# ScalarE issues the DMAs of a scan in a graph layer, and SyncE fetches one gathered set in 64

### Which function is being tuned?

```python
def _L2_gnn_ref(x, W, b, edge_index):
    src, dst = (edge_index[0], edge_index[1])
    x_i = x[dst]
    x_j = x[src]
    feat = jnp.concatenate([x_i, x_j - x_i], axis=-1)
    msg = feat @ W.T + b
    out = jax.ops.segment_max(msg, dst, num_segments=x.shape[0])
    return jnp.where(jnp.isfinite(out), out, 0.0)
...
x = _layernorm(x + _L0_gnn_ref(...))   # two sage convolutions: sums over edges
x = _layernorm(x + _L1_gnn_ref(...))   # gin: sums over edges
x = _layernorm(x + _L2_gnn_ref(x, L2_gnn_W, L2_gnn_b, edge_index))   # maxima over edges
x = _layernorm(x + _L3_gnn_ref(...))   # attention: weighted sums over edges
```

### Which lines change?

The pass EDGE joins the passes in which SP fetches one set in 64 row by row. The stores of the maxima and the loads of the scan's first operand, which SP issued, are issued by ACT behind its copy of a chunk; the store of a chunk follows its own copy, and the operand is loaded two chunks ahead. POOL gathers 7 sets in place of 8 in each eighth chunk. PE reads the last set of that chunk from the slot beside the ring, and a small host-made array holds the node numbers of these sets.

```diff
--- before.py
+++ after.py
@@ -54,7 +54,7 @@
 
 SAGE1, SAGE2, GIN, EDGE, GAT = range(5)
 
-HELPED = (SAGE1, SAGE2, GIN, GAT)
+HELPED = (SAGE1, SAGE2, GIN, EDGE, GAT)
 PAIR = 2 * RING
 PAIRS = LAPS // 2
 HELP_SLOT = RING * J
@@ -381,7 +381,7 @@
                 sp.sem_inc(S["chunks_here"], 1)
 
             def stage_help(q, m):
-                frm = A["help_src"]
+                frm = A["help_src_halves"] if q == EDGE else A["help_src"]
                 if q == GAT:
                     frm = col_dram[0:PAIRS * PAIR * CHUNK].rearrange("(m i p j) -> m i p j", i=PAIR, p=P, j=J
                                                                      )[:, PAIR - 1, :, J - 1]
@@ -474,45 +474,36 @@
 
             first_idx(EDGE)
 
-            def load_starts(a, c):
-                sp.dma_start(starts_b[:, a, :], starts_dram.rearrange("(c e) -> c e", e=CHUNK)
-                             [ds(c, 1), :].rearrange("o e -> (o e)").partition_broadcast(P)
-                             ).then_inc(starts_here[a], 16)
-
-            def store_max(r, c):
-                for h in range(HALVES):
-                    at = r * J + h * Q
-                    sp.dma_start(max_rows.rearrange("(c h p q) f -> c h p q f", h=HALVES, p=P, q=Q)[ds(c, 1), h, :, :, :]
-                                 .rearrange("o p q f -> p (o q) f"),
-                                 ring[:, at:at + Q, 0:D]).then_inc(row_stored[r], 16)
-
-            def edge_chunk(c, lap, r, first=False, refill=True):
-
-                announce(EDGE, r, lap)
+            def edge_chunk(c, m, i, slot=None, refill=True, more=True):
+
+                lap, r = 2 * m + i // RING, i % RING
+                helped = slot is not None
+                if helped and i == PAIR - 1:
+                    sp.wait_ge(S["helped"], 16 * P * m + 16 * P * (HELPED.index(EDGE) * PAIRS + 1))
+                    settle(sp)
+                announce(EDGE, r, lap, pair=(m, i // RING) if helped else None)
                 if refill:
                     stage_idx(EDGE, r, c + RING)
-                if not first or r >= 1:
-                    sp.wait_ge(S["scanned"], c)
+                if not helped:
+                    return
+                if i == 0:
+                    sp.wait_ge(S["help_here"], 16 * m + 16 * (HELPED.index(EDGE) * PAIRS + 1))
                     settle(sp)
-                if refill or r < RING - 1:
-                    load_starts((r + 1) % 2, c + 1)
-                if not first or r >= 2:
-                    sp.wait_ge(S["back_copied"], c - 1)
-                    settle(sp)
-                    store_max((r - 2) % RING, c - 2)
-
-            sp.wait_ge(S["hot_free"], 1)
-            load_starts(0, 0)
+                if i < len(HELP_BATCHES):
+                    help_rows(EDGE, m, slot, sum(HELP_BATCHES[:i]), HELP_BATCHES[i])
+                if i == len(HELP_BATCHES) - 1 and more:
+                    stage_help(EDGE, m + 1)
+
+            stage_help(EDGE, 0)
+            for c in range(2 * PAIR):
+                edge_chunk(c, c // PAIR, c % PAIR, slot=c // PAIR)
+            with sp.Fori(1, PAIRS // 2 - 1) as n:
+                for i in range(2 * PAIR):
+                    edge_chunk(n * (2 * PAIR) + i, 2 * n + i // PAIR, i % PAIR, slot=i // PAIR)
+            for c in range((PAIRS - 2) * PAIR, PAIRS * PAIR):
+                edge_chunk(c, c // PAIR, c % PAIR, slot=c // PAIR % 2, more=c // PAIR < PAIRS - 1)
             for r in range(RING):
-                edge_chunk(r, 0, r, first=True)
-            with sp.Fori(1, LAPS - 1) as lap:
-                for r in range(RING):
-                    edge_chunk(lap * RING + r, lap, r)
-            for r in range(RING):
-                edge_chunk(CHUNKS - RING + r, LAPS - 1, r, refill=False)
-            for c in (CHUNKS - 2, CHUNKS - 1):
-                sp.wait_ge(S["back_copied"], c + 1)
-                store_max(c % RING, c)
+                edge_chunk(CHUNKS - RING + r, PAIRS, r, refill=False)
 
             for r in range(RING):
                 sp.wait_ge(row_stored[r], 16 * HALVES * LAPS)
@@ -820,8 +811,11 @@
             def rows_turn(c, r):
                 pe.wait_ge(S["chunks_here"], c + (EDGE * CHUNKS + 1))
                 for j in range(J):
+                    place = r * J + j
+                    if j == J - 1 and c % PAIR == PAIR - 1:
+                        place = HELP_SLOT + c // PAIR % 2
                     last = turn(ps[:, 2 * (r % 2) + j // Q, :].rearrange("f (p q) -> f q p", q=Q)[:, j % Q, :],
-                                ring[:, r * J + j, 0:D])
+                                ring[:, place, 0:D])
                 last.then_inc(S["rows_turned"], 1)
 
             def back_turn(c, r):
@@ -1053,6 +1047,20 @@
                     chain.leave((GROUPS - 1) // 2)
                 use(GROUPS - 1, 0)
 
+            def load_starts(a, c):
+                act.dma_start(starts_b[:, a, :], starts_dram.rearrange("(c e) -> c e", e=CHUNK)
+                              [ds(c, 1), :].rearrange("o e -> (o e)").partition_broadcast(P)
+                              ).then_inc(starts_here[a], 16)
+
+            def store_max(c, r):
+                act.wait_ge(S["back_copied"], c + 1)
+                settle(act)
+                for h in range(HALVES):
+                    at = r * J + h * Q
+                    act.dma_start(max_rows.rearrange("(c h p q) f -> c h p q f", h=HALVES, p=P, q=Q)[ds(c, 1), h, :, :, :]
+                                  .rearrange("o p q f -> p (o q) f"),
+                                  ring[:, at:at + Q, 0:D]).then_inc(row_stored[r], 16)
+
             def back_copy(c, r):
                 act.wait_ge(S["back_turned"], c + 1)
                 nc.scalar.copy(ring[:, r * J:(r + 1) * J, 0:D],
@@ -1067,16 +1075,23 @@
                                      bias=mv[:, ds(b, 1), 1:2].rearrange("p o t -> p (o t)"),
                                      scale=rstd[:, ds(b, 1)]).then_inc(S["x2_out"], 1)
 
-            def back_lap(lap):
+            def back_lap(lap, last=False):
                 for r in range(RING):
                     back_copy(lap * RING + r, r)
+                    if not last or r < RING - 2:
+                        load_starts(r % 2, lap * RING + (r + 2))
                     if r % 2 == 0:
                         x2_block(lap * (RING // 2) + r // 2)
+                    store_max(lap * RING + r, r)
 
             act.wait_ge(S["z_stats_out"], 1)
+            act.wait_ge(S["hot_free"], 1)
+            for a in range(2):
+                load_starts(a, a)
             back_lap(0)
-            with act.Fori(1, LAPS) as lap:
+            with act.Fori(1, LAPS - 1) as lap:
                 back_lap(lap)
+            back_lap(LAPS - 1, last=True)
             root()
 
             def use_gat(g, half):
@@ -1778,6 +1793,8 @@
         "src": np.concatenate([src, pad]),
         "help_src": np.ascontiguousarray(
             placed(np.concatenate([src, pad])).reshape(CHUNKS, P, J)[PAIR - 1::PAIR, :, J - 1]),
+        "help_src_halves": np.ascontiguousarray(
+            np.concatenate([src, pad]).reshape(CHUNKS, HALVES, P, Q)[PAIR - 1::PAIR, HALVES - 1, :, Q - 1]),
         "src_placed": placed(np.concatenate([src, pad])),
         "dst_placed": placed(np.concatenate([dst, pad])),
         "dst_before": np.concatenate([np.full(1, -1, dst.dtype), dst, pad]),
```

### Where does the old version spend its time?

How to read it: one execution, slowest core, us unless ns; L and a number is a source line. 1 busy time by engine, 2 the same in 40 slices (tenths; PEclk the granted TensorE clock), 3 DMA queues, 4 the chain that set the end, 5 groups by cost and what they waited for, 6 DMA issues and landing times.

```text
span 10180.4 us, 162961 instructions
## 1 busy us (share of the span) xinstructions
PE 5159.9 (51%) x25833; PEld 4737.6 (47%) x25834; DVE 4116.5 (40%) x6764; ACT 1689.6 (17%) x4546; POOL 7397.5 (73%) x7825
## 2 busy tenths in 40 slices
PE   4444566644445665444455553333333156656666
PEld 4444455544444554444444443333333145555555
DVE  4555522322222443222223332222222566666777
ACT  0111111100000110000000121111111034434455
POOL 7777777777777776777777637777777557777776
PEclk7776677666667777666677756666565566666666
DMA  4222222222222222222222125555555242222232
GB/s 97 55 55 55 58 65 65 58 54 54 54 54 56 65 65 54 54 54 54 54 55 55 47 76 134 131 133 131 133 131 133 70 64 55 55 55 55 55 66 61
DMA packets 840202, 732.06 MB, mean 72 GB/s; under 512 B 398892, under 2 KB 688683, under 8 KB 839243
## 3 DMA queue, kind: packets, MB, share of 16 engines
q0 software_dynamic: 250176, 514.44, 20.8%
q1 hardware_dynamic: 509568, 168.25, 7.2%
q10 hardware_dynamic: 79794, 42.71, 1.4%
HBM read 587.72 MB, written 137.01 MB: 71 GB/s over the span
## 4 chain that ended last, share of the span: by engine, by line
POOL 40%; issue 25%; SPq 15%; DMA 7%; DVE 4%; PE 4%; POOLq 2%; ACT 1%; DVEq 1%; ACTq 0%
POOL ring L558 40%; SPq L398 10%; PE ps L628 4%; DMA ring<-z_rows,idx_ring 4%; SPq L394 2%; POOLq L578 2%; DVE onehot L1216 1%; DVE work L1277 1%; SPq L485 1%; SPq L370 1%; SPq L366 1%; DMA ring<-x_rows,idx_ring 1%; SPq L478 1%; DMA ring<-h_rows,idx_ring 1%; DMA ring<-in_x,idx_ring 0%
## 5 line engine op out<-in xcount | busy, mean ns | idle before, releaser
L628 PE MATMUL ps<-ring,onehot 128*128 x18880 | 3711.1, 379 | 3269.3 <-SPq L381 2659.0
L628 PEld LDWEIGHTS ps<-ring,onehot 128*128 128x128 f32 x18880 | 3494.7, 287 | 3462.9 <-issue 3462.5
L558 POOL DMA_INDIRECT ring<-z_rows,idx_ring x1564 | 1475.5, 943 | 661.6 <-issue 475.5
L558 POOL DMA_INDIRECT ring<-wh_rows,idx_ring x1539 | 1453.4, 944 | 580.6 <-issue 454.0
L558 POOL DMA_INDIRECT ring<-x_rows,idx_ring x1539 | 1451.8, 943 | 489.9 <-issue 464.2
L558 POOL DMA_INDIRECT ring<-h_rows,idx_ring x1539 | 1452.1, 944 | 486.2 <-issue 462.6
L558 POOL DMA_INDIRECT ring<-in_x,idx_ring x1539 | 1458.5, 948 | 470.6 <-issue 463.2
L1216 DVE SCALAR_TENSOR_TENSOR onehot<-key,first_node,ps 128x1024 f32<-128x1024 f32 x1180 | 1509.2, 1279 | 690.9 <-issue 666.7
L1228 DVE TENSOR_TENSOR acc<-acc,ps 128x129 f32 x1178 | 337.6, 287 | 3133.0 <-PE ps L628 3076.4
L1677 DVE TENSOR_TENSOR_SCAN work<-onehot,work,ps 128x1024 f32<-128x1024 bf16 x195 | 457.7, 2347 | 1447.0 <-PE ps L631 1447.0
L631 PE MATMUL ps<-ident,ring 128*128 128x128 f32 x1568 | 385.9, 428 | 1200.8 <-SPq L381 1200.8
(11 more groups left out here) (181 smaller groups left out, 3347.7 us busy)
## 6 DMA issues: line engine op xcount, KB each, us to landing
max_rows<-ring SPq DMA_DIRECT2D x392, 256.0 KB, 3.9
onehot<-starts_dram SPq DMA_DIRECT2D x196, 256.0 KB, 3.7
ring<-in_x SPq DMA_DIRECT2D x3072, 0.5 KB
ring<-h_rows SPq DMA_DIRECT2D x3072, 0.5 KB
ring<-x_rows SPq DMA_DIRECT2D x3072, 0.5 KB
ring<-wh_rows SPq DMA_DIRECT2D x3072, 0.5 KB
ring<-z_rows,idx_ring POOLq DMA_INDIRECT x1564
ring<-in_x,idx_ring POOLq DMA_INDIRECT x1539
```

Of the source, the lines that this page charges most:

```text
L558: pool.indirect_dma_start(ring[:, r * J + j, 0:cols], None, table[q], bass.IndirectOffsetOnAxis(idx_ring[:, r, j:j + 1], 0)).then_inc(gath ...
L628: return nc.tensor.matmul(o, lhsT, rhs, start=start, stop=stop)
```

### How long did it take before?

| | before |
|---|---|
| median of 3 runs | 10201.47 us |
| the profiled execution, its own time | 10182.15 us |
| its span | 10180.4 us |
| granted TensorE clock, mean | 0.663 |
| POOL busy | 7397.5 us (73%) |
| PE / DVE / ACT busy | 5159.9 / 4116.5 / 1689.6 us |
| gathers from `z_rows` (EDGE), first and last start | 5995.9 to 7946.8 us |
| mean DMA rate in that stretch, by slices | 131 to 134 GB/s, 5 tenths busy |
| shares of the chain that ended last | POOL 40%, issue 25%, SPq 15%, DMA 7%, DVE 4%, PE 4% |

### What happened to the run time?

About level: a run takes 0.35% less time than it did.

The kernel takes 10168.15 us (median of 5 runs, 10154.66 to 10168.33) against 10201.15 us for the kernel before, timed beside it (median of 5, 10198.35 to 10201.78). The ratio is 0.9965, with a 95% interval of 0.9951 to 0.998. That is 33.0 us less. In both kernels the profiled execution is shorter than the timed ones, so the two traces differ by a little less: spans of 10180.4 and 10152.9 us, 27.5 us apart.

What follows compares the result with a forecast made beforehand. The prediction took POOL's gathers to set the pace in the layer of maxima, with the added work beside the path: 10201.5 - 24 x 1.247 (29.9) = 10171.6 us, predicted as 10172 us, range 10164 to 10215 us.

Steps and rivals of the forecast that it cites:

- The sum: Whole kernel: 10201.5 us less 24 dropped POOL gathers in the layer of maxima at 1.247 us, 29.9 us, gives 10171.6 us.
- ACT has room for three DMA issues in a chunk: Layer of maxima, ACT: three DMA issues join a 1.02 us copy and fit in 8.51 us of idle time.
- The ring slots come free in time for POOL: Layer of maxima: slots free earlier or about as early; SP's announcements up to 3 us late, some 4 us still in hand.
- The way to the other side: Layer of maxima: ACT's 256 KB transfers delay SP's rows 2.5 us a chunk, some 190 us slower; slower by over 0.2%: 0.16.

### Why was the prediction right?

**Main cause.** POOL sets the pace of the layer of maxima, and the change takes 24 of its 1564 gathers away. Each costs 1.247 us (0.943 us of work and about 0.3 us to the next), 29.9 us in all; the layer's stretch in the trace shrank from 1965.75 to 1935.8 us, by 29.9 us. With the row fetches and all else of the change in place, but POOL gathering these sets as well, the kernel took 10189.85 us beside 10192.0 us for the kernel before (ratio 0.9998, interval 0.9989 to 1.0007), and the gain was gone.

**The sum: the time before less these 24 gathers, 10171.6 us.** The measured time is 10168.15 us, 33.0 us less than before where 29.9 were forecast. Timed once more beside each other, on the chip of the experiments, the two kernels differed by 31.5 us, with an interval of the ratio (0.9958 to 0.9982) that spans about 18 to 43 us. What is over 29.9 us is not resolved, and no part of the change could be shown to give it: with only the loads and stores moved to ScalarE (ACT) the ratio was 0.9999.

**ACT has room for three DMA issues in a chunk.** Right. They took it 0.34 us for the load, during the copy of 1.01 us, and 1.27 us for the two stores, within the 9.4 us that stand as idle ahead of the next copy.

**The ring slots come free in time for POOL, with some 4 us in hand at the latest, no later than before.** Right, with a little less in hand. The announcements that SyncE (SP) makes of gathered chunks fall behind over five chunks of 20 rows: they come 10.5 to 10.8 us apart where a chunk of gathers takes 10.0, and the fifth came 53.2 us behind the one that began the round in place of 49.9, 3.3 us late. At the latest chunk the last store had landed 3.2 us before the gather into its slots; over the 24 rounds the median there was 3.2 us and the least 2.2 us. The forecast's 4 us was an estimate without a sum. In the kernel before the median over all chunks was 2.4 us and the least 1.3 us, so the earlier stores more than made up for SP's lateness. POOL's longest gap for a store was the 0.3 us that stands ahead of every gather.

**The way to the other side: ACT's transfers hold up SP's row fetches by 2.5 us a chunk.** It did not happen. Twenty fetches took 8.28 us (median of 120 lots) beside three transfers of 256 KB a chunk, and 8.14 us in the pass with little other traffic. The reading behind the 2.5 us was weak: it put the 2.27 us that two stores once took to issue down to a load under way, but in the chunk before it two stores took the usual 1.30 us as shortly behind a load:

```profile
7006.58 0.34 SPq L478 DMA_DIRECT2D onehot<-starts_dram  x1
7007.26 1.30 SPq L485 DMA_DIRECT2D max_rows<-ring  x2
...
7016.52 0.35 SPq L478 DMA_DIRECT2D onehot<-starts_dram  x1
7017.12 2.27 SPq L485 DMA_DIRECT2D max_rows<-ring  x2
```

But that rival had picked the right engine: SP has little to spare. With the row fetches on SP and the loads and stores left there too, the kernel took 10654.73 us, 463 us more than before. There a chunk with 20 rows took SP 14.0 us in place of 10.7, and POOL waited 3.3 to 4.3 us for slots five times in the eight chunks read. So the move to ACT gains nothing by itself and is what makes the dropped gathers pay. Whether SP could carry both in another order, such as the stores behind the rows, was not tried. The Trainium skill, page "DMA: Bandwidth & Descriptors", section "Issuing engines are not separate DMA queues", says that DMAs of several engines run on the same 16 DMA engines, so that issuing from another engine saves only the sequencer's time, which is usually small beside the DMA itself. The traces agree with the first part as far as they show it (a store landed after 3.7 us issued by ACT, 3.9 us by SP). Of the second, this kernel is the exception: 3.3 us more on the sequencer in a chunk with 20 rows, and what followed from them, cost 463 us.

**What the chain of waits said.** It could mislead here. In the profile after, SP's share of the chain rose from 15 to 25% and POOL's fell from 40 to 32%, and yet POOL sets the pace. The chain follows PE back to SP's announcement and through SP's own row issues, since SP is busy without a break for most of the round, and does not show that SP catches up in the eighth chunk. With POOL gathering all sets the chain gave SP 28% and POOL 29%, in a kernel that took the time of before. What shows POOL as the pace is that its gaps are all 0.30 us, and that the time went back up with the 24 gathers.

### What carries over to other kernels?

Where one engine sets the pace of a stretch, a piece of its work moved to an engine with idle time is worth its count times its spacing from start to start (1.247 us here, not the 0.943 us of the busy row). The engine that takes the work over has to be budgeted over its whole round, with the waits and gaps between its issues, and cleared of other duties first if it doesn't fit. A helper that is also the one to announce data or free buffers must not fall behind by more than the ring's slack, since its lateness comes back to it through the engine that waits.

### What did the runs show of the hardware?

- Row by row is a dear way to gather: 20 fetches of 512 B took SP 8.1 to 8.5 us, 0.41 us each, where one indirect DMA of 128 rows takes POOL 1.247 us, 0.0097 us a row. The exchange pays here only because SP's time was free.
- Moving 512 KB of stores and 256 KB of loads a chunk from SP's queue to ACT's left the busy time of a gather (0.943 and 0.944 us) as it was and the landing of a store nearly so (3.9 and 3.7 us), at 132 to 135 GB/s in the layer. One thing grew: the last gather of a chunk landed 2.5 us after its start before (median) and 3.3 us after it with only the loads and stores moved. That delays SP's announcement and not POOL; the cause was not tested.
- SP's load of 20 node numbers into registers took 1.39 us behind the staging of indices and 2.36 us behind two stores (medians of 120). The cause is open.
- The profiled execution was some 6 to 20 us faster than the timed runs in all but the slowest variant: in the experiments 10182.0 us where the other runs of the kernel before took 10188.8 to 10195.1 us, 10151.5 us where those of the kernel after took 10160 to 10162 us. The cause is not known; it means that spans are to be compared with spans and timed runs with timed runs.
